# Base products by single banks, one product from ScalarE in layer one, twelve dense turns first in layer two

## The diff under test

Three things. Each bank of ps_b is waited for, filled and handed over by itself, its three matmuls one after the other; the semaphores count banks. In the mixed pairs of layer one (80 of 98), DVE takes all four bases of the second half, ACT gives only the share of the first half, and PE brings the messages to ps_m by two transposes in place of four matmuls that add message and share. In layer two 12 dense turns run ahead of the first pair, so that 48 pairs are mixed and 50 pure (before: 56 and 42). The first pair after the mixed ones is unrolled, as its ps_m step still belongs to a mixed pair.

```diff
-DFIRST = (4, 10)
+DFIRST = (4, 12)
 MIXED = tuple(DTURNS - d for d in DFIRST)
+ONE = 4 * MIXED[0]
...
-        shared = sem("shared")
+        shared = [sem(f"shared{h}") for h in range(2)]
...
             def split_rows(s, k):

                 wait(dve, gt_moved, k + 1)
-                wait(dve, based, k * 2 - 2)
+                wait(dve, based, k * 4 - 4)
...
-            def messages(s, k, half):
-
-
-                wait(dve, based, k * 2 + (1 + half))
+            def messages(s, k, half, two):
+
+
                 if half == 0:
                     wait(dve, coef_set, k + 1)
                     wait(dve, msg_t, k - 1)
-                wait(dve, shared, k * 2 + (half + 1))
-                for b in range(half * NB // 2, (half + 1) * NB // 2 - 1):
+                given = half == 0 or two
+                last = (half + 1) * NB // 2 - 1 - given
+                for b in range(half * NB // 2, last + 1):
                     for j in range(2):
                         cf = coef_now[:, s, j * NB + b:j * NB + b + 1]
                         o = msg[:, s, j, :]
                         y = ps_b[half][:, j, b % (NB // 2), :]
                         sofar = share[:, s, 0, j, :] if b == 0 else o
+                        if b % (NB // 2) == 0:
+                            if half == 0:
+                                wait(dve, shared[0], k * 2 + (j + 1))
+                            elif two:
+                                wait(dve, shared[1], k * 2 + (j + 1 - 2 * ONE))
+                            else:
+                                wait(dve, based, k * 4 + (3 + j))
                         if b > 0:
-                            before = 6 + 2 * j if b == NB // 2 else 2 * b + j - 1
+                            before = 7 + j if b == NB // 2 else 2 * b + j - 1
                             dve.wait_ge(linked, k * 16 + before)
                         i = nc.vector.scalar_tensor_tensor(out=o, in0=y, scalar=cf, in1=sofar,
                                                            op0=ALU.mult, op1=ALU.add)
-                        i.then_inc(linked, 2 if b % (NB // 2) == NB // 2 - 2 else 1)
+                        i.then_inc(linked, 3 if given and b == last and j == 0 else 1)
...
-                    if b_:
+                    if b_ and two:
                         make_shares((u + 1) % 2, k - 1, 1)
...
                 def make_shares(s, k, half):

-                    wait(act, based, k * 2 + (1 + half))
...
                     for j in range(2):
-                        i = nc.scalar.activation(share[:, s, half, j, :], ps_b[half][:, j, NB // 2 - 1, :], ACT.Copy,
-                                                 scale=coef_now[:, s, j * NB + b:j * NB + b + 1])
-                    i.then_inc(shared, 1)
+                        wait(act, based, k * 4 + (2 * half + j + 1))
+                        nc.scalar.activation(share[:, s, half, j, :], ps_b[half][:, j, NB // 2 - 1, :], ACT.Copy,
+                                             scale=coef_now[:, s, j * NB + b:j * NB + b + 1]).then_inc(shared[half], 1)
...
                     wait(pe, gt_moved, k + 1)
-                    wait(pe, linked, k * 16 - (8 if half == 0 else 0))
-                    wait(pe, shared, k * 2 + (half - 1))
...
-                    o = [ps_b[half][:, j, :, :].rearrange("p b d -> p (b d)") for j in range(2)]
                     for j in range(2):
-                        nc.tensor.matmul(o[j], gT_hi[:, s, j, :], hi, start=True, stop=False)
-                        nc.tensor.matmul(o[j], gT_hi[:, s, j, :], lo, start=False, stop=False)
-                    wait(pe, gt_rest, k + 1)
-                    for j in range(2):
-                        i = nc.tensor.matmul(o[j], gT_lo[:, s, j, :], hi, start=False, stop=True)
-                    i.then_inc(based, 1)
+                        o = ps_b[half][:, j, :, :].rearrange("p b d -> p (b d)")
+                        wait(pe, linked, k * 16 + (half * 8 + j - 9))
+                        nc.tensor.matmul(o, gT_hi[:, s, j, :], hi, start=True, stop=False)
+                        nc.tensor.matmul(o, gT_hi[:, s, j, :], lo, start=False, stop=False)
+                        if j == 0:
+                            wait(pe, gt_rest, k + 1)
+                        nc.tensor.matmul(o, gT_lo[:, s, j, :], hi, start=False, stop=True).then_inc(based, 1)
...
                     if c_:
                         wait(pe, linked, k * 16 - 16)
-                        wait(pe, shared, k * 2 - 2)
                         wait(pe, scanned, k - 2)
                         for j in range(2):
-                            nc.tensor.matmul(ps_m[:, j, :], msg[:, s, j, :], ident[:, :], start=True, stop=False)
-                            i = nc.tensor.matmul(ps_m[:, j, :], share[:, s, 1, j, :], ident[:, :],
-                                                 start=False, stop=True)
+                            if two:
+                                nc.tensor.matmul(ps_m[:, j, :], msg[:, s, j, :], ident[:, :], start=True, stop=False)
+                                i = nc.tensor.matmul(ps_m[:, j, :], share[:, s, 1, j, :], ident[:, :],
+                                                     start=False, stop=True)
+                            else:
+                                i = nc.tensor.transpose(ps_m[:, j, :], msg[:, s, j, :], ident[:, :])
                         i.then_inc(msg_t, 1)
```

More of the change, by code:

```diff
@@ L603, in split_basis @@
                 if l:
-                    dve.wait_ge(based, 2 * PAIRS)
+                    dve.wait_ge(based, 4 * PAIRS)
                 nc.vector.tensor_tensor(basis_lo[:, :], basis_raw.rearrange("p b d -> p (b d)"),
@@ L739, in dense_half, with step_m @@
                         move_y(t * 4 + (H + i - 1), j // 2, j % 2 * Q)
-                def step_m(it, u, a_, m_, c_, dense=None, l=l, K=K):
+                def step_m(it, u, a_, m_, c_, dense=None, two=True, l=l, K=K):
                     if m_:
-                        messages((u + 1) % 2, it * G + (K + u - 1), 0)
+                        messages((u + 1) % 2, it * G + (K + u - 1), 0, two)
                     if a_:
@@ L749, in step_m @@
                     if m_:
-                        messages((u + 1) % 2, it * G + (K + u - 1), 1)
+                        messages((u + 1) % 2, it * G + (K + u - 1), 1, two)
                     if c_:
@@ L765, in mixed @@
                         step_m(q * 2 + i // 2, i % 2, True, not first or i > 0, not first or i > 1,
-                               (q + DFIRST[l], i) if l else None)
+                               (q + DFIRST[l], i) if l else None, l > 0)
                 mixed(0, True)
@@ L782, in _ @@
                     move_y(h + 1, 0, Q, TAILQ - Q, TAIL)
-                with dve.Fori(2 * MIXED[l], TURNS) as it:
+                for u in range(G):
+                    step_m(2 * MIXED[l], u, True, True, True, None, l > 0 or u > 0)
+                with dve.Fori(2 * MIXED[l] + 1, TURNS) as it:
                     for u in range(G):
@@ L900, in dense_half, with step_m @@
                         move_y(h - 1, j // 2, j % 2 * Q)
-                def step_m(q, i, next_, a_, d_, dense=None, b_=True, l=l, K=K, H=H):
+                def step_m(q, i, next_, a_, d_, dense=None, b_=True, two=True, l=l, K=K, H=H):
                     u = i % 2
@@ L913, in step_m @@
                             wait(act, run_t, k - (LAG - 1))
-                        wait(act, based, k * 2 - 2)
+                        wait(act, based, k * 4 - 4)
                         wait(act, gt_rest, k - 1)
@@ L937, in make_shares @@
                     for j in range(2):
-                        i = nc.scalar.activation(share[:, s, half, j, :], ps_b[half][:, j, NB // 2 - 1, :], ACT.Copy,
-                                                 scale=coef_now[:, s, j * NB + b:j * NB + b + 1])
-                    i.then_inc(shared, 1)
+                        wait(act, based, k * 4 + (2 * half + j + 1))
+                        nc.scalar.activation(share[:, s, half, j, :], ps_b[half][:, j, NB // 2 - 1, :], ACT.Copy,
+                                             scale=coef_now[:, s, j * NB + b:j * NB + b + 1]).then_inc(shared[half], 1)
                 if l:
-                    act.wait_ge(based, 2 * PAIRS)
+                    act.wait_ge(based, 4 * PAIRS)
                     split_basis(l)
@@ L950, in mixed @@
                     for i in range(4):
-                        step_m(q, i, True, True, not first, (q + DFIRST[l], i), not first or i > 0)
+                        step_m(q, i, True, True, not first, (q + DFIRST[l], i), not first or i > 0, l > 0)
                 if l == 0:
@@ L988, in _ @@
                     move_y(h + 1, 0, Q, TAILQ - Q, TAIL)
-                with act.Fori(MIXED[l], PAIRS // 4) as q:
+                for i in range(4):
+                    step_m(MIXED[l], i, True, True, True, None, True, l > 0 or i > 0)
+                with act.Fori(MIXED[l] + 1, PAIRS // 4) as q:
                     for i in range(4):
```

(17 more changed lines are left out.)

## What the kernel has to compute

```python
W = einsum('rb,bio->rio', w_comp, basis)                 # 16 relations, 8 bases
agg = segment_sum(h[src], dst * 16 + rel, 50000 * 16).reshape(50000, 16, -1)
out = relu(einsum('nri,rio->no', agg, W) + h @ loop_w + bias)   # a layer; two of them
x = layernorm(x + layer2(layer1(x)))
```

## Where the time went without the edit

| | |
|---|---|
| median of 3 runs | 1368.21 us (1367.88 to 1370.05) |
| the profiled execution, its own time | 1370.17 us |
| its span in the profile | 1368.4 us |
| busy: PE, DVE, POOL, ACT | 81%, 79%, 74%, 61% |
| POOL: last scatter of layer one, first gather of layer two | 633.58 us, 638.76 us |
| POOL: first and last scatter of layer two | 886.19 us, 1254.19 us |
| DVE: first operation of the final stage | 1176.60 us |

### One profiled run, no edit

The page is one execution under the profiler, slowest core; times in us unless marked ns, Lnnn a source line. Parts: engine busy times, 40 slices in busy tenths (PEclk is TensorE's granted clock), DMA queues, the critical chain, the costliest instruction groups (busy, mean ns, idle before and its releaser), DMA issues.

```text
span 1368.4 us, 33598 instructions
## 1 busy us (share of the span) xinstructions
PE 1112.7 (81%) x7262; PEld 982.4 (72%) x7262; DVE 1079.1 (79%) x3661; ACT 840.2 (61%) x2494; POOL 1006.3 (74%) x801
## 2 busy tenths in 40 slices
PE   3789999999999999977799999999999999300000
PEld 3778988988988988866689889898888888200000
DVE  3657777777777769943388888888799999996886
ACT  1356666666666665533366666666566666596888
POOL 5877777788888888887777777788888888886000
PEclk9899999999999999989999999999999999655555
DMA  6885544466666663569854444466663447799996
GB/s 162 278 269 191 171 146 156 142 137 134 126 128 140 128 124 35 83 136 275 284 183 153 146 154 147 142 129 139 121 153 35 54 54 192 199 351 360 423 421 278
DMA packets 123759, 242.16 MB, mean 177 GB/s; under 512 B 18610, under 2 KB 76592, under 8 KB 123056
## 3 DMA queue, kind: packets, MB, share of 16 engines
q1 hardware_dynamic: 48368, 180.69, 35.7%
q0 software_dynamic: 69856, 57.85, 28.9%
q10 hardware_dynamic: 5488, 3.15, 0.8%
HBM read 137.06 MB, written 104.56 MB: 177 GB/s over the span
## 4 chain that ended last, share of the span: by engine, by line
PE 56%; DMA 16%; POOL 15%; issue 6%; ACT 2%; SPq 2%; DVE 2%; POOLq 0%; ACTq 0%; DVEq 0%
POOL nodes L495 15%; PE ps_y L1045 10%; PE ps_b L1142 9%; PE ps_b L1143 9%; PE ps_b L1146 9%; DMA nodes<-store,put_i 6%; PE ps_x L1034 5%; PE ps_m L1180 4%; PE ps_m L1179 4%; DMA store<-nodes 4%; DMA xin<-nodes 3%; PE ps_g L1163 2%; PE ps_g L1168 2%; ACT store L1011 2%; DMA out_rows<-store 1%
## 5 line engine op out<-in xcount | busy, mean ns | idle before, releaser
L495 POOL DMA_INDIRECT nodes<-store,put_i x392 | 617.8, 1576 | 119.4 <-issue 99.3
L670 DVE SCALAR_TENSOR_TENSOR msg<-ps_b,coef_now,msg 128x128 f32<-128x128 f32 x1960 | 541.1, 343 | 126.7 <-ACT share L938 121.9
L938 ACT ACTIVATE share<-ps_b,coef_now 128x128 f32<-128x128 f32 x784 | 245.5, 364 | 366.9 <-PE ps_b L1146 358.8
L1142 PE MATMUL ps_b<-basis_hi,gT_hi 128*128 128x512 f32 x784 | 341.7, 436 | 2.1 <-ACT gT_hi L861 2.1
L1143 PE MATMUL ps_b<-basis_lo,gT_hi 128*128 128x512 f32 x784 | 308.2, 393 | 0.0
L522 POOL DMA_INDIRECT store<-in_x,src_i x196 | 195.8, 999 | 66.8 <-issue 59.4
L1146 PE MATMUL ps_b<-basis_hi,gT_lo 128*128 128x512 f32 x784 | 243.1, 391 | 0.0
L522 POOL DMA_INDIRECT store<-nodes,src_i x196 | 187.7, 957 | 63.1 <-issue 63.1
L1045 PE MATMUL ps_y<-loop_w,xT 128*128 128x128 f32 x1560 | 216.3, 283 | 12.1 <-DVE yout L727 9.0
L1045 PEld LDWEIGHTS ps_y<-loop_w,xT 128*128 128x128 f32 x1560 | 196.7, 198 | 19.7 <-issue 17.0
L1146 PEld LDWEIGHTS ps_b<-basis_hi,gT_lo 128*128 128x128 f32 x784 | 147.6, 188 | 33.4
(11 more groups left out here) (96 smaller groups left out, 1256.8 us busy)
## 6 DMA issues: line engine op xcount, KB each, us to landing
nodes<-yout SPq DMA_DIRECT2D x96, 512.0 KB
store<-in_x SPq DMA_DIRECT2D x39, 640.0 KB, 17.0
store<-nodes SPq DMA_DIRECT2D x39, 640.0 KB, 16.9
out_rows<-store SPq DMA_DIRECT2D x39, 640.0 KB, 17.3
xin<-nodes SPq DMA_DIRECT2D x48, 512.0 KB
xin<-in_x SPq DMA_DIRECT2D x47, 512.0 KB
nodes<-store,put_i POOLq DMA_INDIRECT x392, 3.4
store<-same_d POOLq DMA_DIRECT2D x5, 1152.0 KB, 8.2
```

The source lines that it names most:

```text
L495: pool.indirect_dma_start(out=nodes[l][:, :], out_offset=bass.IndirectOffsetOnAxis(ap=put_i[:, c:c + 1], axis=0), in_=sums[:, c, :], in_of ...
L670: i = nc.vector.scalar_tensor_tensor(out=o, in0=y, scalar=cf, in1=sofar, op0=ALU.mult, op1=ALU.add)
L938: i = nc.scalar.activation(share[:, s, half, j, :], ps_b[half][:, j, NB // 2 - 1, :], ACT.Copy, scale=coef_now[:, s, j * NB + b:j * NB + b ...
L1142: nc.tensor.matmul(o[j], gT_hi[:, s, j, :], hi, start=True, stop=False)
```

## A guess before measuring

The end was taken to hang on when DVE and ACT begin the final stage: 37 us less in layer one, 8.6 us more in layer two, some 28 us earlier. At 0.78 kept, 1368 - 22 = 1346 us, range 1335 to 1359.

## Measured

The edit saved 1.7% of the run time.

The changed kernel takes 1345.82 us (median of 4, 1342.33 to 1347.41) beside 1368.05 us before; the ratio is 0.9833 with a 95% interval of 0.9811 to 0.9856, so it is 1.7% faster. The profiled execution took 1342.33 us, the fastest of the four, with a span of 1340.5 us.

What follows compares the result with a forecast made beforehand.

Steps and rivals of the forecast that it cites:

- The limit of a mixed pair: Layer one's mixed pairs: PE and DVE each full at 4.75 us, about 4.95 us expected; 37 us less over 80 pairs.
- surcharge: Layer one's mixed pairs: PE and DVE, both full, wait on each other, making 4.75 us about 4.95 us.
- that GpSimd holds no pairs back: Both layers: POOL's gathers and scatters keep their length, ahead of layer one's pairs and behind layer two's; no delay.
- The single banks in pure pairs: Layer two's pure pairs, 4.24 us: bound by DVE, 99% busy, so the single-bank handover gives next to nothing.
- Twelve turns up front: Layer two's start: two more turns cost 18 us, eight pairs made pure return 9.4 us; net 8.6 us more.
- the final stage begin 28 us earlier: End of layer two: DVE reaches the final stage some 28 us earlier.
- 0.78 of each microsecond: Final stage beside scatters ending near 1254 us: between 0.54 and 1 of each microsecond won remains, say 0.78; 22 us.

## Afterwards

### Why the prediction came out right, and where its terms were off

**The main cause.** The kernel is faster because TensorE, busy all the time in layer one's 80 mixed pairs (the pairs of edge chunks that carry a quarter turn of the dense part each), has less to do there. Two transposes replace four float32 matmuls, which takes away six passes of about 0.11 us a pair, and the pair fell from 5.41 to 4.76 us, by 0.65 us. With this part alone, both banks handed over together and ten turns up front, the pair was 4.76 us as well and the kernel took 1341.18 us against 1366.59 us. The same part ended a wait of VectorE for ScalarE's share, 1.25 us in each of these pairs. No run separates the two; TensorE's 160 busy of 160 us before, and a fall by just its six passes, speak for TensorE's work. The Trainium skill, Perfetto Trace Analysis, section Transposes, advises to have logical transposes done as transposes and not as standard matmuls; by that rule the trace agrees, with 2 passes where there were 8 (two of the four matmuls only added a share, which is no longer there to add).

**The limit of a mixed pair, and its size.** The prediction took the least time of each engine from the rows (4.75 us each) and added 0.2 us because each would wait for the other: 4.95 us, 37 us in 80 pairs. There was no such surcharge. The pair ran at 4.76 us with TensorE and VectorE both at least 96% busy, with single banks and without, and 80 x 0.65 = 52 us came out. Layer one's last scan (its last sum over equal destinations) stood 55.6 us earlier.

**The step that failed: that GpSimd holds no pairs back.** The prediction had GpSimd's gathers ahead of layer one's pairs and its scatters behind layer two's, and left out what the scatters themselves release. Layer two's bases are loaded over sums that must have been scattered, and the load stands ahead of the first node loads in one DMA queue. GpSimd freed that place at about 552 us, before the change and after it. With layer one shorter, TensorE reached layer two sooner than that and stood idle for 21.18 us. With the load of the bases moved behind the first dense turns that idle time vanished, and the kernel took 1327.46 us. So of the 55.6 us won in layer one only 34.5 reached layer two.

**The single banks in pure pairs.** The prediction called the effect next to nothing, as VectorE was 99% busy in the pairs without a dense part. With the single banks alone (each PSUM bank waited for, filled and handed over by itself) such a pair fell from 4.24 to 4.11 us, about 6 us in layer two's 50 of them; with the share moved and both banks handed over together it took 4.20 us, so at least 0.09 of the 0.13 us are the single banks'. A busy share of 99% hid it: overlapping records leave no gap to see. Between 1000 and 1100 us VectorE's next message began on average 0.77 us after the start of a scan before, and 0.66 us after it in the changed kernel. With both banks together and the share moved that was 0.65 us too, and the time was lost ahead of the second half's messages instead, which began 0.45 us after the start of the operation before them in place of 0.36. An estimate puts TensorE at its limit there too: a mixed pair of 5.41 us less the dense part's 12 passes of 0.11 us is 4.09 us. The Trainium skill, Perfetto Trace Analysis, section Matmuls, wants independent groups to go round the PSUM banks so that emptying one overlaps the next group's matmuls; the 0.09 to 0.13 us a pair agree with it.

**Twelve turns up front.** Forecast was a net loss of 8.6 us at the start of the final stage (two turns of 9.0 us, less eight pairs freed of their dense part). By the traces with ten and with twelve the two turns cost 16.2 us and the pairs gave 12.1 us back, a net loss of 4 us from layer two's first dense transpose to its last scan. With ten turns the kernel took 1338.84 us, likely but not certainly less than with twelve, as the intervals of the ratios just overlap. The sign was right in the traces, the size half.

**What arrives at the end.** The prediction had the final stage begin 28 us earlier, and it began 35.9 us earlier: about 19 us more won in layer one, 6 in the pure pairs and 4 in the turns, less a wait of 21 us. It counted 0.78 of each microsecond as kept, because the scatters end where they did and more of the final stage runs beside them. The profiled executions bear the size out: with the final stage beginning at 1176.60, 1160.84, 1140.69 and 1121.00 us it lasted 191.8, 194.2, 199.8 and 205.6 us, so a quarter of what is won at its beginning is given back in it (13.8 of 55.6 us). The reason fits but was not tested by itself: before, the stage moved 302 GB/s while scatters ran beside it (1176.6 to 1256 us) and 374 GB/s after them. Between the two profiled executions the span fell by 27.9 us; they are the slowest run before and the fastest after. The median fell by 22.2 us. That the forecast of 22 us meets it so closely is luck: its errors partly cancel, and the four runs after spread over 5 us.

### What to carry to other kernels

Price a moved operation by the least time of each engine in the stretch; here two engines, both at 96% or more, cost no surcharge for waiting for each other. Then ask what the stretch behind it waits for that was never late until now: here one weight load, waiting for slow scatters and placed ahead of the next layer's inputs in the same queue, took 21 of 55 us. When engines are near 100% busy, read the period of the work and not the busy share.

### What was not expected of the hardware

A float32 matmul of 128 columns shows as two passes 0.11 us apart, a float32 transpose of the same shape as one, so the transpose costs half on PE (clock 1.00 in this stretch). PE and DVE, both at 96% or more, held the same period of 4.76 us in four kernels for 60 pairs. GpSimd's issues kept their pace: from 1000 to 1100 us 54 scatters before and 55 after, and in all six kernels layer two's last scatter came between 1252 and 1261 us, though the final stage began up to 55.6 us earlier.
